# Joined maxima and turned outputs moved from VectorE's banks to the score banks and ScalarE

**Profile.** The page is one execution under the profiler, slowest core; times in us unless marked ns, Lnnn a source line. Parts: engine busy times, 40 slices in busy tenths (PEclk is TensorE's granted clock), DMA queues, the critical chain, the costliest instruction groups (busy, mean ns, idle before and its releaser), DMA issues.

```text
span 924.8 us, 15164 instructions
## 1 busy us (share of the span) xinstructions
PE 731.8 (79%) x4993; PEld 359.5 (39%) x4993; DVE 589.7 (64%) x992; ACT 486.1 (53%) x985; POOL 247.8 (27%) x392
## 2 busy tenths in 40 slices
PE   1884589888888898989887856792099999999970
PEld 1441122222222232222222654451056666666650
DVE  5578689998889989998980477431034444444434
ACT  3572277777777777787777423240033343333320
POOL 1584011011111110111010031677523333333330
PEclk9996599999999999999999955896599999999995
DMA  6134102222221121222211000111201111111109
GB/s 189 62 121 158 38 4 72 72 73 72 70 66 54 52 67 47 63 72 73 73 37 37 1 0 1 40 52 52 63 26 42 40 44 44 41 41 41 41 14 272
DMA packets 62849, 56.15 MB, mean 61 GB/s; under 512 B 8429, under 2 KB 54824, under 8 KB 62780
## 3 DMA queue, kind: packets, MB, share of 16 engines
q1 hardware_dynamic: 57580, 45.51, 18.0%
q0 software_dynamic: 4320, 8.47, 2.8%
q10 hardware_dynamic: 880, 1.28, 0.4%
HBM read 33.26 MB, written 22.48 MB: 60 GB/s over the span
## 4 chain that ended last, share of the span: by engine, by line
PE 48%; DVE 24%; issue 6%; POOL 6%; ACT 5%; DMA 4%; SPq 4%; DVEq 0%; ACTq 0%; POOLq 0%
DVE mx L848 18%; PE ps L1121 9%; PE ps L1257 7%; PE ps L1270 7%; PE ps L1271 7%; POOL x_scr L584 6%; PE ps L1107 5%; ACT arena L676 4%; PE ps L1075 3%; PE ps L1249 3%; SPq L432 2%; PE ps L1092 2%; DMA k_scr<-arena 2%; SPq L511 1%; PE ps L1193 1%
## 5 line engine op out<-in xcount | busy, mean ns | idle before, releaser
L848 DVE TENSOR_REDUCE mx<-ps 128x2 f32<-128x1024 f32 (+3 forms) x352 | 341.2, 1024 | 28.1 <-PE ps L1075 27.9
L676 ACT ACTIVATE arena<-ps 128x512 f32<-128x512 f32 x576 | 300.2, 604 | 76.6 <-PE ps L1107 75.1
L1107 PE MATMUL ps<-arena 51*128 51x512 bf16 (+4 forms) x768 | 177.3, 329 | 23.2 <-ACT arena L676 19.0
L1075 PE MATMUL ps<-arena 48*128 48x512 bf16 (+4 forms) x768 | 164.9, 343 | 32.4 <-DVE mx L848 27.7
L1121 PE MATMUL ps<-arena,v_all 128*9 128x512 f32 (+3 forms) x1536 | 154.7, 490 | 10.1 <-ACT arena L676 10.0
L1006 DVE TENSOR_TENSOR v_all<-v_all,ps 128x512 f32<-128x512 f32 x71 | 48.8, 687 | 119.7 <-PE ps L1271 119.7
L600 POOL DMA_INDIRECT y_scr<-v_all,idx_u x71 | 69.4, 977 | 149.5 <-ACT v_all L735 143.3
L1107 PEld LDWEIGHTS ps<-arena 63*128 63x128 bf16 (+1 forms) x768 | 51.5, 94 | 136.1 <-ACT arena L676 110.6
L554 POOL CAST m_part<-m_neg 16x128 bf16<-16x128 f32 x32 | 9.0, 280 | 355.1 <-DVE m_neg L858 355.1
L1001 DVE COPY v_all<-ps 128x512 f32<-128x512 f32 x71 | 49.1, 692 | 48.8 <-PE ps L1249 48.8
L742 ACT ACTIVATE v_all<-ps 128x512 f32<-128x512 f32 x71 | 42.4, 597 | 68.4 <-PE ps L1270 68.4
(11 more groups left out here) (148 smaller groups left out, 747.0 us busy)
## 6 DMA issues: line engine op xcount, KB each, us to landing
v_all<-x_scr SPq DMA_DIRECT2D x71, 65.0 KB, 1.8
arena<-y_scr SPq DMA_DIRECT2D x16, 256.0 KB, 5.3
x_scr<-zero_sb SPq DMA_DIRECT2D x5, 780.0 KB, 8.8
q_scr<-arena SPq DMA_DIRECT2D x8, 384.0 KB, 3.1
k_scr<-arena SPq DMA_DIRECT2D x8, 384.0 KB, 4.2
arena<-q_scr SPq DMA_DIRECT2D x32, 96.0 KB
arena<-k_scr SPq DMA_DIRECT2D x32, 96.0 KB
x_all<-in_L_attn_x_dram SPq DMA_DIRECT2D x4, 512.0 KB, 8.4
```

The lines of the kernel that those rows point to most:

```text
L676: act.activation(prob[:, rr % 3, j:j + len(prs), 0:w], ps[4 + n % 3][:, 0:len(prs) * w].rearrange("p (j t) -> p j t", t=w), ACT.Exp, scale ...
L848: ins = dve.tensor_reduce(dst[:, :, r:r + n_r, qt % TC], two[:, :, at:at + n_r * w].rearrange("p h (a w) -> p h a w", w=w), AX.X, ALU.max)
L1075: ins = pe.matmul(banks[:, 2 * (n % 2) + h, at:at + w], q_op[i % 3][HALF_ROWS * h:HALF_ROWS * h + rows, r, qt * P:qt * P + P], k_op[i % 3] ...
L1107: ins = pe.matmul(ps[4 + n % 3][:, a * w + at:a * w + at + sw], k_op[i % 3][HALF_ROWS * h:HALF_ROWS * h + rows, pr, kt * P:kt * P + P], q_ ...
```

**Timings so far.**

| what | value |
|---|---|
| median of 3 runs | 926.47 us (926.22 to 927.62) |
| the profiled execution | 926.58 us, span 924.8 us |
| busy over the span | PE 731.8 us, DVE 589.7, ACT 486.1, POOL 247.8 |
| busy in 200 to 300 us (attention) | PE 89.03 us, DVE 90.48, ACT 78.25, granted clock 1.00 |
| busy in 495 to 500 us (attention, maxima all done) | PE 3.82 us, DVE 0.00, ACT 4.49 |
| attention's rounds | about 107 to 515 us of the span |

**Task.**

```python
q = rope((x @ wq).reshape(B, T, 16, 8)); k = rope((lat @ wk_up).reshape(B, T, 16, 8))
v = (lat @ wv_up).reshape(B, T, 16, 8)
scores = einsum('bqhd,bkhd->bhqk', q, k) / sqrt(8)
scores = where(key_page <= query_page, scores, lowest)      # pages of 32 tokens
attn = softmax(scores, axis=-1)
out = einsum('bhqk,bkhd->bqhd', attn, v).reshape(B, T, 128)
x = x + out @ wo
x = x + moe(layernorm(x))                                   # 8 experts, the best 2 per token, and a shared one
```

**Patch.** The score banks' order of use now holds the turned maxima and turned outputs as well, numbered by `AT`. ScalarE empties both kinds: it negates the maximum into `m_neg`, and it copies the turned output into a new SBUF tile `o_t`, from which VectorE divides after the units of the round. VectorE's banks hold maxima alone. A maximum is turned in a round after the one of its last unit, and `LEAD` goes from 4 to 6 units.

```diff
-LEAD = 4
+LEAD = 6
...
+def ring_numbers():
+
+    order = list(EXTRAS[-1])
+    for rr in range(-1, LAST + 1):
+        if rr + 1 < LAST:
+            order += [("score", rr + 1, k) for k in range(len(TILES[(rr + 1) % NR]))]
+        if rr >= 0:
+            order += EXTRAS.get(rr, [])
+    return {x: n for n, x in enumerate(order)}
...
         o_sb = sb("o_sb", [P, 2, W])
+        o_t = sb("o_t", [P, W])
...
             def outputs(i, c):
                 act.wait_ge(s_pv, i * NR + (NR if c else 3))
                 if i >= 1:
-                    act.wait_ge(s_dq, TURN_AT[(i - 1, c)] + 1)
+                    act.wait_ge(s_sc, AT[("out", i - 1, c)] + 1)
                 act.activation(o_sb[:, c], o_ps, ACT.Copy).then_inc(s_ob, 1)
 
+            def empty_max(i, c):
+                n = AT[("max", i, c)]
+                act.wait_ge(s_sc, n + 1)
+                if i >= 1:
+                    act.wait_ge(s_ms, (i * 2 + c - 1) * 4)
+                act.activation(m_neg[:, c], ps[4 + n % 3][0:HG * TC, 0:P], ACT.Copy, scale=-1.0).then_inc(s_ex, 1)
+
+            def empty_out(i, c):
+                n = AT[("out", i, c)]
+                act.wait_ge(s_sc, n + 1)
+                act.wait_ge(s_at, i * 2 + c)
+                act.activation(o_t[:], ps[4 + n % 3], ACT.Copy).then_inc(s_ex, 1)
...
                 exps(rr, tiles[3:])
+                if rr >= 1:
+                    for x in EXTRAS.get(rr - 1, []):
+                        (empty_max if x[0] == "max" else empty_out)(*x[1:])
...
-                elif kind == TURN_MAX:
-                    if i >= 1:
-                        dve.wait_ge(s_ms, (i * 2 + c - 1) * 4)
-                    dve.tensor_scalar(m_neg[:, c], two[0:HG * TC, 0, 0:P], -1.0, None, ALU.mult).then_inc(s_rd, 1)
-                else:
-                    o = two[:, 0].rearrange("p (t j e) -> p t j e", t=TC, j=HG)
...
+            def divide(i, c):
+
+                dve.wait_ge(s_ex, AT[("out", i, c)] + 1)
+                o = o_t[:].rearrange("p (t j e) -> p t j e", t=TC, j=HG)
+                rec = o_rec[:, c].rearrange("p (t j) -> p t j", t=TC)
+                dve.reciprocal(rec, o[:, :, :, D]).then_inc(s_or, 1)
+                dve.wait_ge(s_or, i * 2 + c + 1)
+                k, g = i // GB * TB + c * TC, i % GB
+                dve.tensor_tensor(attn[:, k:k + TC, 32 * g:32 * g + 32].rearrange("p t (j d) -> p t j d", j=HG),
+                                  o[:, :, :, 0:D], rec.unsqueeze(3).to_broadcast([P, TC, HG, D]),
+                                  ALU.mult).then_inc(s_at, 1)
+
+            for rr in range(-1, LAST + 2):
+                if rr < LAST:
+                    for unit in MAX_SLOTS[rr + 1]:
+                        take(*unit)
+                for x in EXTRAS.get(rr - 1, []):
+                    if x[0] == "out":
+                        divide(*x[1:])
...
-            def turn(n, kind, i, c):
-                bank = ps[2 * (n % 2)]
-                pe.wait_ge(s_rd, n - 1)
...
+            def turn_max(i, c):
+                n = AT[("max", i, c)]
+                pe.wait_ge(s_rd, LAST_MAX[(i, c)] + 1)
+                if c == 1:
+                    pe.wait_ge(s_m1, i + 1)
+                if n >= 3:
+                    pe.wait_ge(s_ex, n - 2)
+                pe.transpose(ps[4 + n % 3][0:HG * TC, 0:P], mx[:, c].rearrange("p j t -> p (j t)"),
+                             ident[:]).then_inc(s_sc, 1)
+
+            def turn_out(i, c):
+                n = AT[("out", i, c)]
+                pe.wait_ge(s_ob, i * 2 + c + 1)
+                pe.wait_ge(s_ex, n - 2)
+                for t in range(TC):
+                    ins = pe.transpose(ps[4 + n % 3][:, t * P:t * P + P], o_sb[:, c, t * P:t * P + P], ident[:])
+                ins.then_inc(s_sc, 1)
...
                 add_values(rr)
-                for x in MAX_SLOTS[rr + 1]:
-                    if x[1] != MAX:
-                        turn(*x)
-            turn(*MAX_SLOTS[LAST + 1][0])
+                for x in EXTRAS.get(rr, []):
+                    (turn_max if x[0] == "max" else turn_out)(*x[1:])
+            turn_out(NG - 1, 1)
```

More of the change, by code:

```diff
@@ L87 @@
 TILE_AT = [sum(len(f) for f in TILES[:r]) for r in range(NR + 1)]
-def tile_number(rr, k=0):
-    return rr // NR * TILE_AT[NR] + TILE_AT[rr % NR] + k
-MAX, TURN_MAX, TURN_OUT = range(3)
-LEAD = 4
+LEAD = 6
 MAX_UNITS = [[(3, 0, r, 0, W)] for r in range(PAIRS)]
@@ L108, in max_slots @@
 def max_slots():
-    slots, n, todo, turn = [], 0, 0, 0
-    last = {}
+    slots, n, turn = [], 0, 2
+    last, turns = {}, {-1: [("max", 0, 0), ("max", 0, 1)]}
     for rr in range(-1, LAST):
-        here = []
+        here, n0 = [], n
         for k in range(NM + LEAD if rr < 0 else len(TILES[(rr + 1) % NR]) // 2):
[L116 to L128, removed]
+            if n < NG * NM:
+                i, u = divmod(n, NM)
+                here.append((n, i, u))
+                last[(i, 0 if u < MAX_FIRST else 1)] = n
+                n += 1
+        i, c = divmod(turn, 2)
+        if rr >= 0 and turn < 2 * NG and n >= i * NM + (NM if c else MAX_FIRST) and last[(i, c)] < n0:
+            turns[rr] = [("max", i, c)]
+            turn += 1
@@ L129, in max_slots @@
         if rr >= 1 and (rr - 1) % NR in ENDS:
-            here.append((n, TURN_OUT, (rr - 1) // NR, ENDS[(rr - 1) % NR]))
-            n += 1
+            turns[rr] = turns.get(rr, []) + [("out", (rr - 1) // NR, ENDS[(rr - 1) % NR])]
         slots.append(here)
[L133 to L139, removed]
@@ L140 @@
-LAST_MAX = {x[2]: x[0] for s in MAX_SLOTS for x in s if x[1] == MAX}
-N_UNITS = MAX_SLOTS[-1][-1][0] + 1
+    turns[LAST] = [("out", NG - 1, 1)]
+    assert turn == 2 * NG
+    return slots, turns, last
+MAX_SLOTS, EXTRAS, LAST_MAX = max_slots()
+N_UNITS = NG * NM
+def ring_numbers():
[6 more added lines that the diff above has]
+    return {x: n for n, x in enumerate(order)}
@@ L144, in build, with scored @@
+AT = ring_numbers()
+def scored(rr):
+    return AT[("score", rr, len(TILES[rr % NR]) - 1)] + 1
 def build(nc, x, wq, w_down, wk_up, wv_up, wo, gate_w, gate_k, up_k, down_k, sh_gate, sh_up, sh_down,
@@ L330, in build @@
         s_or = sem("o_reciprocal")
+        s_at = sem("attn_tile_ready")
         s_pass = [sem("dve_passed"), sem("pool_passed")]
@@ L485, in _ @@
                 if i + 3 < NG:
-                    sp.wait_ge(s_sc, tile_number(NR * (i + 1)))
+                    sp.wait_ge(s_sc, scored(NR * i + NR - 1))
                     load(i + 3)
@@ L550, in split @@
                 k = (i * 2 + c) * 4
-                pool.wait_ge(s_rd, MAX_TURN_AT[(i, c)] + 1)
+                pool.wait_ge(s_ex, AT[("max", i, c)] + 1)
                 if i >= 1:
@@ L670, in exps @@
                     prs, h = TILES[rr % NR][k]
-                    n = tile_number(rr, k)
+                    n = AT[("score", rr, k)]
                     act.wait_ge(s_sc, n + 1)
@@ L682, in outputs @@
                 if i >= 1:
-                    act.wait_ge(s_dq, TURN_AT[(i - 1, c)] + 1)
+                    act.wait_ge(s_sc, AT[("out", i - 1, c)] + 1)
                 act.activation(o_sb[:, c], o_ps, ACT.Copy).then_inc(s_ob, 1)
+            def empty_max(i, c):
[9 more added lines that the diff above has]
+                act.activation(o_t[:], ps[4 + n % 3], ACT.Copy).then_inc(s_ex, 1)
+            for x in EXTRAS[-1]:
+                empty_max(*x[1:])
             for k in range(4):
@@ L693, in _ @@
                 exps(rr, tiles[3:])
+                if rr >= 1:
+                    for x in EXTRAS.get(rr - 1, []):
+                        (empty_max if x[0] == "max" else empty_out)(*x[1:])
+            for x in EXTRAS.get(LAST - 1, []):
+                (empty_max if x[0] == "max" else empty_out)(*x[1:])
             outputs(NG - 1, 1)
+            empty_out(NG - 1, 1)
             def project_out(b, half):
@@ L837, in _, with take @@
             rests(NCH - 1)
-            def take(n, kind, i, c):
+            def take(n, i, u):
                 two = banks[:, 2 * (n % 2):2 * (n % 2) + 2]
                 dve.wait_ge(s_dq, n + 1)
[L843 to L854, removed]
-                elif kind == TURN_MAX:
-                    if i >= 1:
-                        dve.wait_ge(s_ms, (i * 2 + c - 1) * 4)
-                    dve.tensor_scalar(m_neg[:, c], two[0:HG * TC, 0, 0:P], -1.0, None, ALU.mult).then_inc(s_rd, 1)
-                else:
-                    o = two[:, 0].rearrange("p (t j e) -> p t j e", t=TC, j=HG)
[L861 to L867, removed]
@@ L869, in _ @@
-            for here in MAX_SLOTS:
-                for unit in here:
-                    take(*unit)
+                if i >= 1 and u in (0, MAX_FIRST):
+                    dve.wait_ge(s_sc, AT[("max", i - 1, 0 if u == 0 else 1)] + 1)
+                both = len({(qt, ck) for qt, ck, r, at, w in MAX_UNITS[u]}) == 1 and len(MAX_UNITS[u]) == 2
+                for qt, ck, r, at, w in MAX_UNITS[u][:1] if both else MAX_UNITS[u]:
```

(34 more changed lines are left out.)

**Outcome.** Run time went down by 0.95%.

| what | before | after |
|---|---|---|
| median | 926.71 us (926.22 to 927.62, 4 runs) | 918.08 us (917.03 to 918.88, 4 runs) |
| the profiled execution | 926.58 us, span 924.8 us | 917.03 us, span 915.2 us |
| one group of the steady state | 25.32 us | 24.76 us |
| busy in 200 to 300 us | PE 89.03, DVE 90.48, ACT 78.25 us | PE 91.20, DVE 89.37, ACT 84.89 us |

The ratio is 0.9905, with a 95% interval of 0.9888 to 0.9922: faster by 1%, clear of the noise. Nearly all of it comes from the attention's rounds. The last output is turned at 514.39 us before and at 504.91 us after, 9.48 of the span's 9.6 us earlier.

The account below looks back on a forecast made before the run. No engine alone was taken to bound the attention's rounds, but a chain through VectorE and TensorE; -1.0 + 0.6 = -0.4 us per group, times 15 is -6 us, with +0.6 at the last output and about 0 for the lead: 921 us, range 909 to 935.

Parts of the forecast that it names:

- What bounds the stage: Attention's rounds: no engine alone bounds them; the chain passes from VectorE's reductions to TensorE and back, 25.3 us per group.
- TensorE's waits for VectorE's banks: Attention's steady state: 11.7 us in 300, 1.0 us per group, mostly behind turns holding a pair's bank; the period can lose this.
- ScalarE's copies: Attention's groups: two copies of 0.60 us and two of about 0.27 added, 1.7 us per group, 0.6 us lengthening the period.
- The sum: Attention's steady state: -1.0 + 0.6 = -0.4 us per group, times 15 is -6 us.
- Which turns matter: Attention's groups: VectorE's waits for turned outputs, 17.2 us over 23, 1.5 us per group, were listed as taken off it.
- The negations taken off VectorE: Attention's groups: two negations of 0.27 us per group were listed as taken off VectorE.
- The ends: Attention's start and end: last output's path +0.6 us for a copy; two more units of lead about 0.
- the tail: Attention's end: the last output gains a copy on its path, +0.6 us.
- The lead's worth: Two more units of lead fall where TensorE waits for the first maxima's rows, about 0.
- The rival: Attention's three score banks are the true limit: all 1.7 us of copies lengthen each group, 937.5 us; slower given 0.33.

**Why the prediction was right, and where its sizes were off.**

The prediction said 921 us, from 909 to 935, and faster as the likeliest; the kernel takes 918.08 us, 0.9905 of before. The main cause is that a joined maximum's turn no longer takes a place in the rotation of VectorE's two pairs of banks. There it made TensorE wait for VectorE with the unit behind it, and VectorE then stood idle for want of that unit. Against a kernel with the new order and both kinds of turns back in the pairs, moving the maxima alone took the period of a group from 25.34 to 24.65 us; with ScalarE negating but the place in the pairs kept it stayed at 25.32 us.

- **What bounds the stage: right.** It was said that no engine bounds it alone and that the chain runs through VectorE's reductions and TensorE. Before, the reductions were 42.4% of the chain in a window of two groups, and 27.3% after.
- **TensorE's waits for VectorE's banks, 1.0 us per group, are what can be lost: right in kind, too large.** In a group of the steady state they were 1.05 us (0.16, 0.35 and 0.54) and are 0.27, a gain of 0.8 us where 1.0 was put. The period gained 0.69 us where only the maxima were moved.
- **ScalarE's copies, 1.7 us per group of which 0.6 would lengthen it: mis-sized.** This is the step that failed. Moving the outputs alone, with 1.2 us of copies per group, lengthened the period by 0.10 us, and adding them to the moved maxima by 0.11 us (24.65 to 24.76); both are net of what the outputs' places gave back. The small copies cost nothing to be seen: with ScalarE negating and the place kept the period went from 25.34 to 25.32 us. TensorE's waits for ScalarE did not rise (20.6 us in 300 before, 20.2 after). A second set of the same copies cost 0.38 us per group.
- **The sum.** -1.0 + 0.6 = -0.4 us per group was forecast, -0.56 measured. Times 15 that is 8.4 us against 6. Both terms were too large and their errors have opposite signs, so the sum came out closer than its parts; that much is luck.
- **Which turns matter: left open there, and not as the rows suggest.** The prediction took VectorE's 17.2 us of waits for turned outputs as 1.5 us per group and listed them among what is taken off. But 7.3 us of them are one wait behind the last maxima, so the steady state has 0.9 us per group. Taking those off won nothing: with the outputs moved alone the time was 1.0021 of before (0.9994 to 1.0048), and VectorE's idle time only moved to its reductions (24.0 us against 13.1 with both kinds back).
- **The negations taken off VectorE: worth nothing by themselves.** With as many negations of 0.20 us put back on VectorE, without a bank, the kernel took 918.28 us and kept its period of 24.76 us.
- **The ends: the tail right, the order and the lead not nothing.** From the last output's turn to the first turn of the next stage it is 507.37 - 504.91 = 2.46 us against 516.18 - 514.39 = 1.79 us, +0.67 where +0.6 was put. The lead of 6 units did not delay the first scores much (107.03 against 106.86 us). The lead's worth was put at about 0, but with both turns back in the pairs, the new order and this lead, the period was the old one (25.34 us) and the outputs behind the last maxima came 0.92 us earlier than before. The 8.4 us from the period and a gain of this size make 9.3 of the 9.48 us by which the last output is turned earlier.
- **The rival, a ring of three score banks that passes on all 1.7 us of copies, 937.5 us: it fell.** Even the copies made twice stayed at 924.12 us.

Left open: how much of the outputs' 0.10 us is copies and how much was given back by their places. That an output's turn costs little because VectorE is ahead there is read from the waits; no run moved an output's turn to a round in which VectorE is behind.

**What to carry to other kernels.**

In a rotation of two buffers a small item can be dear: the turned maxima, 0.27 us of emptying each, cost 0.69 us per group. Such an item takes away the overlap of its neighbour, and the loss shows as a wait of the producer behind it, not as work of the consumer. The larger turned outputs in the same rotation cost almost nothing, so size does not tell. Before work is moved to relieve an engine, find whose wait in the producer's order follows it; a consumer's own idle time for an item (17.2 us here) may be worth nothing, and may hold a single long wait that is no part of the steady state. Idle time alone does not price a copy either: 1.2 us per group cost 0.1 us net, and 1.7 us more, on an engine still idle 3.7 us per group, cost 0.38.

**What the runs showed of the hardware that was not expected.**

TensorE's granted clock can fall before the attention ends, and executions of one kernel differ in their mean clock and time. In the profiled run with the maxima moved alone it fell from full speed to half at about 496 us, with TensorE busy up to then, and the attention's last output was turned at 507.34 us; in the changed kernel's run it stayed at full speed to 505 us. It also fell in the runs with the negations back and with the copies made twice, and in the four others not before the attention's end. The windows of the first kernel (length, busy of PE, PEld, DVE, ACT and POOL, granted clock, DMA share, GB/s):

```profile
490.00:495.00 5.00, 4.51 (x38) 1.24 (x30) 0.55 (x2) 3.89 (x9) 0.00 (x0) 1.00 0.00 0
495.00:500.00 5.00, 4.59 (x18) 0.67 (x22) 0.00 (x0) 3.63 (x8) 0.00 (x0) 0.59 0.02 3
500.00:505.00 5.00, 4.74 (x28) 0.91 (x24) 0.00 (x0) 2.45 (x5) 0.00 (x0) 0.50 0.00 0
```

That kernel's five runs form two groups: 913.54 and 914.79 us at a mean clock of 0.918 and 0.916, and 918.85 to 919.96 us at 0.912 to 0.910; the profiled one, 919.85 us, is of the second. The kernel before does the same: 14 of 20 runs took 923.37 to 927.36 us at 0.916 or more, and 6 took 930.18 to 931.43 us at 0.911 or less. Where in the program the clock fell in the runs that were not profiled is not shown.

So a median of few runs can be off by some 4 us, as much as half of this change. At a mean clock of 0.915 or more the medians are 925.7 us before, 924.75 with both turns back, 918.08 with all moved, and 914.2 with the maxima moved alone. The last is from two runs only, but it says with the periods (24.65 against 24.76 us) that moving the outputs as well made the kernel slower. The period in the steady state, at full clock in all these kernels, tells them apart to 0.1 us.
